# A graph layer in seven stages: update loads reshaped, VectorE work moved in the node phase, counts inverted once

### What does this kernel compute?

```python
xn = layernorm(x)
# graph part
e   = relu(concat([xn[src], edge_attr]) @ W1 + b1) @ W2 + b2
agg = segment_sum(e, dst) / maximum(count(dst), 1)[:, None]
g   = layernorm(relu(concat([xn, agg, u]) @ W3 + b3) @ W4 + b4 + xn) * gamma + beta
# second order linear attention, 8 heads of 32
q, k, v = split(xn @ Wqkv.T + bqkv)
y = 0.5 * einsum(qn, qn, kv_mod) + s**2 * einsum(qn, kv) + s**4 * vsum   # kv_mod[i,j,e] = sum_n kn_i kn_j v_e
x = x + g + (y[1:] / y[0]) @ Wproj.T + bproj
# 16 experts, the two best of each node
x = x + layernorm(z + moe(z)) * gamma2 + beta2,  z = layernorm(x)
```

### Which lines change?

Node phase: the bias b1 comes in through a third matmul of one row, and ScalarE copies `proj` out in place of VectorE's add; the keys' far product goes from VectorE to GpSimd; the load of x is issued one tile earlier. The store of the last tile's `proj`, and of the last tile's output in the combining stage, is split into 48 and 5 rows.

Update phase: the loads of a unit are cut into transfers with the partitions as their first dimension; `head_a` is loaded as soon as its products are made, `head_b` has a semaphore for each half. The counts are moved to 25 partitions, inverted once, and a matmul with one column of the identity spreads a tile's inverse over the partitions. z is scaled ahead of the next tile's `spread`, and centred ahead of `head`.

```diff
+def row_parts(r):
+    return [(0, P)] if r == P else [(0, EVEN), (EVEN, LAST)]      # EVEN = LAST // 16 * 16
...
 # node phase, GpSimd
+                    pool.wait_ge(k_ready, t + 1)
+                    if known(t, 1):
+                        pool.wait_ge(q_far, t)
+                    nc.gpsimd.tensor_tensor(kv[p][0:r, :, FAR:FAR + HQ], kv[p][0:r, :, 0:HQ], kv[p][0:r, :, HQ:HD], ALU.mult).then_inc(far_ready, 1)
                     pool.wait_ge(q_scaled, t + 1)
+                    pool.wait_ge(far_ready, t + 1)
...
 # node phase, sync
-                    ahead = t + 2 if not isinstance(t, int) or t + 2 < NT else None
-                    if ahead is not None:
-                        n = LAST if isinstance(t, int) and t == NT - 3 else P
-                        sp.dma_start(x_in[p][0:n, :], x_d[bass.ds(ahead * P, n), :]).then_inc(x_loaded[p], 16)
                     sp.dma_start(d["xn"][bass.ds(t * P, r), :], xn[p][0:r, :]).then_inc(xn_stored[p], 16)
+                    if known_before(t, NT - 3):
+                        n = LAST if isinstance(t, int) and t == NT - 4 else P
+                        sp.wait_ge(xn_ready, t + 2)
+                        sp.dma_start(x_in[1 - p][0:n, :], x_d[bass.ds((t + 3) * P, n), :]).then_inc(x_loaded[1 - p], 16)
...
 # node phase, VectorE
-                    dve.wait_ge(p_done, t + 1)
-                    if known(t, 2):
-                        dve.wait_ge(p_stored[p], 16 * i)
-                    nc.vector.tensor_tensor(proj[p][0:r, :], ps_p[0:r, :], b1_all[0:r, :], ALU.add).then_inc(p_ready, 1)
...
-                    nc.vector.tensor_tensor(kv[p][0:r, :, FAR:FAR + HQ], kv[p][0:r, :, 0:HQ], kv[p][0:r, :, HQ:HD], ALU.mult).then_inc(far_ready, 1)
...
 # node phase, ScalarE (between the norm and the copy of the keys) and TensorE
+                    nc.scalar.activation(proj[p][0:r, :], ps_p[0:r, :], ACT.Copy).then_inc(p_ready, 1)
...
+                    nc.tensor.matmul(ps_p[0:r, :], c["ones"][0:1, 0:r], b1_row[:, :], start=False, stop=True).then_inc(p_done, 1)
...
 # update phase, sync
-                def load_unit(g):
...
-                        for half in range(2):
-                            sp.dma_start(to, bass.AP(tensor=qT_d.tensor, offset=features(LINES - 1, j, h, g), ap=[[row, HD], [LINES * row, FB], [1, n]])).then_inc(head_in[p], 16)
-                        sp.dma_start(to, bass.AP(tensor=qT_d.tensor, offset=features(0, j, h, g), ap=[[row, LINES], [row, HD], [1, n]])).then_inc(head_in[p], 16)
-                    sp.dma_start(plain[p][:, 0:w], bass.AP(tensor=qT_d.tensor, offset=features(0, j, 0, g), ap=[[WIDE, PER], [row, HD], [1, w]])).then_inc(tail_in[p], 16)
-                    for k in range(2):
-                        sp.dma_start(tail[p][:, k, 0:w], bass.AP(tensor=qT_d.tensor, offset=features(0, j + k, 0, g), ap=[[WIDE, 2], [row, TW], [1, w]])).then_inc(tail_in[p], 16)
+                def load_a(g):
+                    for h, n in lanes_of(g):
+                        for line in range(LINES):
+                            sp.dma_start(to, bass.AP(tensor=qT_d.tensor, offset=features(line, j, h, g), ap=[[row, HD], [1, n]])).then_inc(a_in[p], 16)
+                def load_b(g):
+                    for k in range(2):
+                        for h, n in lanes_of(g):
+                            for half in range(2):
+                                sp.dma_start(to, bass.AP(tensor=qT_d.tensor, offset=features(LINES - 1 + 2 * k * LINES, j, h, g),
+                                                         ap=[[row, HD], [LINES * row, 2], [1, n]])).then_inc(b_in[p][k], 16)
+                def load_tail(g):
+                    for h in range(PER):
+                        sp.dma_start(plain[p][h * HD:(h + 1) * HD, 0:w], bass.AP(tensor=qT_d.tensor, offset=at, ap=[[row, HD], [1, w]])).then_inc(tail_in[p], 16)
+                        sp.dma_start(tail[p][half:half + TW, k, 0:w], bass.AP(tensor=qT_d.tensor, offset=at, ap=[[row, TW], [1, w]])).then_inc(tail_in[p], 16)
...
+                    if t + 2 < NU + 2:
+                        sp.wait_ge(s["heads_made"], 2 * t + 2)
+                        load_a(t + 2)
...
 # update phase, TensorE, in aggregate(t)
+                    pe.wait_ge(s["inverse_made"], 1)
+                    nc.tensor.matmul(ps_inv[:, 0:r], c["ident"][0:NT, t:t + 1].to_broadcast([NT, P]), counts[:, 0:r], start=True, stop=True).then_inc(s["agg_done"], 1)
...
 # update phase, ScalarE
-                    spread(t + 1, 0)
-                    spread(t + 1, 1)
                     if f is not None:
                         root2(f)
                         scale_z(f)
+                    spread(t + 1, 0)
+                    spread(t + 1, 1)
...
 # update phase, VectorE
-                    link(nc.vector.tensor_scalar(cnt[:, 0:r], c["acc"][:, FB, t * P:t * P + r], 1.0, None, ALU.max))
-                    link(nc.vector.reciprocal(cnt[:, 0:r], cnt[:, 0:r]))
...
-                    nc.vector.tensor_tensor(aggT[t % 2][:, 0:r], aggT[t % 2][:, 0:r], cnt[:, 0:r], ALU.mult).then_inc(s["agg_ready"], 1)
+                    nc.vector.tensor_tensor(aggT[t % 2][:, 0:r], aggT[t % 2][:, 0:r], ps_inv[:, 0:r], ALU.mult).then_inc(s["agg_ready"], 1)
...
-                    head(t + 1, 0)
                     if f is not None:
                         centre_z(f)
+                    head(t + 1, 0)
```

More of the change, by code:

```diff
@@ L21 @@
 LAST = N - (NT - 1) * P
+EVEN = LAST // 16 * 16
 ET = E // P
@@ L90, in each_tile @@
     half = NT // 2
-    with eng.Fori(2, half - 1) as i:
+    with eng.Fori(2, half - 2) as i:
         body(2 * i, i, 0, P, P)
         body(2 * i + 1, i, 1, P, P)
+    body(NT - 5, half - 2, 0, P, P)
+    body(NT - 4, half - 2, 1, P, P)
     body(NT - 3, half - 1, 0, P, P)
@@ L285, in node_phase @@
         wqkv = l.sb("wqkv", [P, 2, 3 * D])
-        b1_all = l.sb("b1_all", [P, HID])
+        b1_row = l.sb("b1_row", [1, HID])
         bqk_all = l.sb("bqk_all", [P, 2 * D])
@@ L388, in _ @@
                 sp.dma_start(wqkv[:, :, :], a["wqkvT"].rearrange("(c k) f -> k c f", c=2)).then_inc(weights_in, 16)
-                sp.dma_start(b1_all[:, :], rows(a["b1"], P, HID)).then_inc(weights_in, 16)
+                sp.dma_start(b1_row[:, :], rows(a["b1"], 1, HID)).then_inc(weights_in, 16)
                 sp.dma_start(bqk_all[:, :], rows(a["bqkv"], P, 2 * D)).then_inc(weights_in, 16)
@@ L402, in body @@
                     sp.wait_ge(xn_ready, t + 1)
-                    ahead = t + 2 if not isinstance(t, int) or t + 2 < NT else None
-                    if ahead is not None:
-                        n = LAST if isinstance(t, int) and t == NT - 3 else P
-                        sp.dma_start(x_in[p][0:n, :], x_d[bass.ds(ahead * P, n), :]).then_inc(x_loaded[p], 16)
+                    if isinstance(t, int) and t == 0:
+                        sp.dma_start(x_in[0][:, :], x_d[2 * P:3 * P, :]).then_inc(x_loaded[0], 16)
                     sp.dma_start(d["xn"][bass.ds(t * P, r), :], xn[p][0:r, :]).then_inc(xn_stored[p], 16)
+                    if known_before(t, NT - 3):
+                        n = LAST if isinstance(t, int) and t == NT - 4 else P
+                        sp.wait_ge(xn_ready, t + 2)
+                        sp.dma_start(x_in[1 - p][0:n, :], x_d[bass.ds((t + 3) * P, n), :]).then_inc(x_loaded[1 - p], 16)
                     sp.wait_ge(xT_ready, t + 1)
@@ L411, in body @@
                     sp.wait_ge(p_ready, t + 1)
-                    sp.dma_start(d["proj"][bass.ds(t * P, r), :], proj[p][0:r, :]).then_inc(p_stored[p], 16)
+                    for r0, r1 in row_parts(r):
+                        sp.dma_start(d["proj"][bass.ds(t * P + r0, r1 - r0), :], proj[p][r0:r1, :]).then_inc(p_stored[p], 16)
                     if known(t, 1):
@@ L418, in _ @@
                 for p in range(2):
-                    for stored in (xn_stored, xT_stored, p_stored):
+                    for stored in (xn_stored, xT_stored):
                         sp.wait_ge(stored[p], 16 * ((NT + 1 - p) // 2))
+                    sp.wait_ge(p_stored[p], 16 * ((NT + 1 - p) // 2 + 1 - p))
                     sp.wait_ge(qT_stored[p], 32 * ((NT + 1 - p) // 2))
@@ L495, in keys @@
                     dve.wait_ge(k_ready, t + 1)
-                    nc.vector.tensor_tensor(kv[p][0:r, :, FAR:FAR + HQ], kv[p][0:r, :, 0:HQ], kv[p][0:r, :, HQ:HD], ALU.mult).then_inc(far_ready, 1)
                     dve.wait_ge(k_copied, t + 1)
                     products(nc, kv[p], feat[p], r).then_inc(feat_ready, 1)
-                    dve.wait_ge(far_ready, t + 1)
                     dve.wait_ge(feat_ready, t + 1)
@@ L562, in square, with copy_proj @@
                     nc.scalar.activation(sq[0:r, :, :], raw[0:r, :, :], ACT.Square).then_inc(sq_ready, 1)
+                def copy_proj(t, i, p, r):
+                    act.wait_ge(p_done, t + 1)
+                    if known(t, 2):
+                        act.wait_ge(p_stored[p], 16 * i)
```

(108 more changed lines are left out.)

### What did one profiled run look like?

How to read it: one execution, slowest core, us unless ns; L and a number is a source line. 1 busy time by engine, 2 the same in 40 slices (tenths; PEclk the granted TensorE clock), 3 DMA queues, 4 the chain that set the end, 5 groups by cost and what they waited for, 6 DMA issues and landing times. The chain is left out here.

```text
span 1763.2 us, 28399 instructions
## 1 busy us (share of the span) xinstructions
PE 1489.0 (84%) x8220; PEld 917.1 (52%) x8221; DVE 1072.8 (61%) x2198; ACT 679.1 (39%) x1446; POOL 658.3 (37%) x673
## 2 busy tenths in 40 slices
PE   5888885899999999998578888888878179999786
PEld 3334332333333333332467776777766079999632
DVE  4888884566666666665456667666666534444266
ACT  1545453444444444444234444444443023333232
POOL 3323223777777777775000000100001512222274
PEclk9999996999999999999789999899998579999955
DMA  3232323988888888885545555555552378222154
GB/s 93 75 104 85 103 82 101 326 263 260 263 260 262 263 262 261 264 260 168 133 114 139 138 147 151 145 143 138 139 144 61 116 248 284 68 71 71 52 155 133
DMA packets 158141, 288.53 MB, mean 164 GB/s; under 512 B 28520, under 2 KB 103517, under 8 KB 158061
## 3 DMA queue, kind: packets, MB, share of 16 engines
q1 hardware_dynamic: 106204, 147.03, 28.3%
q0 software_dynamic: 42640, 132.14, 23.6%
q10 hardware_dynamic: 9216, 8.39, 1.6%
HBM read 241.78 MB, written 45.69 MB: 163 GB/s over the span
## 5 line engine op out<-in xcount | busy, mean ns | idle before, releaser
L824 POOL DMA_INDIRECT e_hid<-proj_kept,n_src x416 | 396.0, 952 | 143.2 <-issue 136.8
L839 PE MATMUL e_ps_h<-n_w1b,e_attr 128*128 128x512 f32 x832 | 392.8, 611 | 26.0 <-DVE e_hid L921 13.7
L921 DVE TENSOR_TENSOR e_hid<-e_ps_h,e_hid 128x1024 f32<-128x1024 f32 x207 | 252.3, 1223 | 154.3 <-PE e_ps_h L839 98.9
L953 ACT ACTIVATE e_hid<-e_hid 128x1024 f32<-128x1024 f32 x207 | 218.6, 1056 | 297.9 <-DVE e_hid L921 293.7
L839 PEld LDWEIGHTS e_ps_h<-n_w1b,e_attr 128*128 128x128 f32 x832 | 148.4, 190 | 273.1 <-issue 170.9
L1690 POOL DMA_INDIRECT rows_kept<-u_z,u_row x50 | 50.1, 1002 | 488.2 <-DVE u_row L1606 467.1
L1491 DVE TENSOR_TENSOR u_head_b<-u_head_a,u_head_b 128x2048 f32<-128x2048 f32 (+1 forms) x52 | 112.0, 2158 | 120.6 <-ACT u_head_b L1387 120.5
L1958 ACT ACTIVATE m_hT<-m_ps_h,w_b 128x128 f32<-128x128 f32 x256 | 73.0, 368 | 200.0 <-PE m_ps_h L1919 200.0
L1201 PE MATMUL u_ps_h<-u_xT,v_w 128*128 128x128 f32 (+1 forms) x800 | 144.1, 310 | 1.2 <-DVE u_aggT L1482 1.2
L379 POOL TENSOR_TENSOR a_qs<-a_qs 128x128 f32<-128x128 f32 (+1 forms) x25 | 74.0, 2960 | 173.3 <-ACT a_qs L591 173.3
L1919 PEld LDWEIGHTS m_ps_h<-m_zT,m_w_tile 128*128 128x128 f32 x1024 | 127.5, 196 | 5.0 <-DVE m_zT L1986 1.8
(11 more groups left out here) (298 smaller groups left out, 2082.2 us busy)
## 6 DMA issues: line engine op xcount, KB each, us to landing
e_attr<-in_attrT SPq DMA_DIRECT2D x34, 768.0 KB, 6.1
u_head_b<-qT_kept SPq DMA_DIRECT2D x48, 512.0 KB
w_w<-in_ew SPq DMA_DIRECT2D x32, 512.0 KB, 5.6
u_head_a<-qT_kept SPq DMA_DIRECT2D x24, 512.0 KB
m_z<-rows_kept ACTq DMA_DIRECT2D x64, 128.0 KB, 2.1
outs_kept<-m_y POOLq DMA_DIRECT2D x64, 128.0 KB, 2.2
e_hid<-proj_kept,n_src POOLq DMA_INDIRECT x416, 3.8
proj_kept<-a_proj SPq DMA_DIRECT2D x24, 256.0 KB, 2.0
```

The costliest lines, as they stand in the source:

```text
L824: nc.gpsimd.indirect_dma_start(out=hid[slot][0:r, lane, :], out_offset=None, in_=d["proj"][:, :], in_offset=bass.IndirectOffsetOnAxis(ap=c ...
L839: last = nc.tensor.matmul(ps_h[j][0:r, lane % 2, :], attr[p][:, at:at + r], w1b[:, :], start=True, stop=True)
L921: last = nc.vector.tensor_tensor(hid[slot][:, 2 * j:2 * j + 2, :], ps_h[j][:, :, :], hid[slot][:, 2 * j:2 * j + 2, :], ALU.add)
L953: last = nc.scalar.activation(hid[slot][:, 2 * j:2 * j + 2, :], hid[slot][:, 2 * j:2 * j + 2, :], ACT.Relu)
```

### How fast was the old version?

| what | before |
| --- | --- |
| time, median of 3 runs | 1764.42 us (1762.07 to 1772.44) |
| profiled execution: its own time, its span | 1764.86 us, 1763.2 us |
| busy: TensorE, VectorE, ScalarE, GpSimd | 1489.0, 1072.8, 679.1, 658.3 us |
| node phase (132 to 176 us): TensorE, VectorE, ScalarE busy | 38.31, 38.82, 22.79 us, granted clock 1.00 |
| update phase (1000 to 1100 us): TensorE, VectorE, ScalarE busy | 85.69, 67.84, 43.30 us, granted clock 0.92, DMA share 0.53 |
| VectorE, the whole update phase: products of `head` (L1491) | 52 of 2.158 us in the mean |
| VectorE, update phase: reciprocal and maximum of the counts | 0.953 and 0.216 us in the mean |
| VectorE, node phase: proj add (L478), far product (L496) | 0.682 and 0.292 us in the mean |
| GpSimd, node phase: far product of the queries (L379) | 2.960 us in the mean |

### What happened to the run time?

Faster: a run takes 4.2% less time than it did.

The changed kernel takes 1691.2 us (median of 4 runs, 1690.34 to 1694.49) against 1764.56 us for the kernel before in the same comparison. The ratio is 0.9582, with a 95% interval of 0.9554 to 0.9609: 4.2% faster, 73 us.

A forecast was written before the change was run, and what follows sets the result against it. VectorE's update loop (some 16.4 us, TensorE about 16) was to set a 17.2 us period with waits, saving 67 us; node phase 0 to 5 us, ends 5 us more, counts 2 us back: 1694 us, range 1662 to 1726.

The forecast's parts named there:

- The node phase gives 0 to 5 us of the 25 us that leave VectorE: Node phase, 25 tiles: VectorE loses the proj add and far product, some 25 us together; only 0 to 5 us gained.
- The update period falls from 20 to 17.2 us: Update phase: the period of 19.98 us becomes 17.2 us with waits, 2.8 us less, 67 us over 24 tiles.
- VectorE's loop: Update phase: 10.7 us from start of z to y_raw plus 5.7 us to the next start of z, some 16.4 us.
- the allowance for waits: Update phase: unnamed waits that take the period from VectorE's some 16.4 us to the 17.2 us forecast.
- TensorE's share of the loop: Update phase: TensorE, with one small matmul more, needs about 16 us per tile at full clock.
- The loads land earlier: Update phase: even loads land earlier, where ScalarE idled 2.99 us per tile for head loads; no separate gain given.
- The other outcome that the forecast named: Update phase: 16 head loads per unit keep queue or transfers busier, about 1785 us; slower by over 1% had chance 0.02.
- z ahead of the copies frees TensorE: Update phase: z scaled ahead of the copies, so TensorE no longer waits for z behind the second layer; no separate size.
- VectorE drops 1.2 us of inversion per tile: Update phase: VectorE loses 1.2 us of inversion per tile, counted within its loop of some 16.4 us.
- The ends: 5 us more from first loads and split stores, 2 us back for the counts: Faster first loads and evenly split last stores may give 5 us; the counts' round trip takes 2 us back.

### Why was the prediction right?

The forecast was 1694 us in a range of 1662 to 1726, and the kernel took 1691.2. The main cause is the shape of the update phase's query loads, cut with 32 or 64 rows as their first dimension where `head_a`, `plain` and `tail` had 4, 4 and 2. With all those loads put back in the changed kernel, in shape and time, it took 1765.2 us, with an update period (from one tile's `y_raw` to the next) of 19.93 us against 19.89 us before and 17.33 us with the whole change. With these shapes alone put back it took 1829.97 us. With the new loads alone in the kernel before it took 1655.5 us, ratio 0.9343.

*The node phase gives 0 to 5 us of the 25 us that leave VectorE.* Right: 3.4 us. VectorE lost the proj add and the far product, and stands idle instead. From the timeline of the changed kernel in that phase:

```profile
150.02 0.62 ACT L573 ACTIVATE a_sq<-a_raw 128x512 f32<-128x512 f32 x1
...
150.67 0.69 DVE L495 TENSOR_REDUCE a_ssq<-a_sq 128x16 f32<-128x512 f32 x1 [1.26 <-ACT a_sq L573]
...
153.22 4.43 DVE L739 TENSOR_TENSOR a_feat<-a_kv 128x4096 f32<-128x4096 f32 x1 [0.44 <-ACT a_kv L605]
```

The two waits, 1.26 us for the square and 0.44 us for the copy of the keys, are those that the forecast named; the next `ssq` starts 9.69 us later, against a mean of 9.82 us before. The forecast rested on reading which engine's work ends last, and not on VectorE's busy time.

*The update period falls from 20 to 17.2 us.* Right in size: 17.33 us. VectorE's loop was put at 10.7 us from the start of z to `y_raw` and 5.7 us from there to the next start of z, with 0.8 us for waits; the two measured 10.42 and 6.92. The second was 1.2 us short: TensorE's first attention matmul waits 1.19 us for VectorE's division, and VectorE then waits 1.24 us for the projection. That the allowance for waits covered it was luck, for the wait was not named. TensorE's share of the loop, put at 16 us, was right: with the copies put back ahead of z it is busy all the time, and the period is 16.18 us.

*The loads land earlier.* Right, but only half of the reason was seen. The forecast has evenly cut loads land earlier; it does not count what the old ones did to their queue. The trace before had it: the sync queue was held 21.17 us in the 21.62 us of one unit, 12.22 us of it at issuing two tail loads whose first dimension is 2. The other outcome that the forecast named, 1785 us if 16 loads per unit keep the queue busier, did not come: a queue without free time was the state of the kernel before, and with more and better cut loads it stood free for 3.68 us in the tile that was read.

*z ahead of the copies frees TensorE.* Wrong as a gain. TensorE's wait for z is gone, but it is gone with the old order too: it came from copies that were late themselves. With the loads in time the copies could start at once, and behind z they start 2.3 us later than they could, so VectorE waits 2.70 us for the first. With the old order and all else changed the kernel took 1661.84 us: the new order costs 28 us by the periods (24 times 17.33 less 16.18), 29 us by the medians and 35 us by the ratios to the kernel before, which took 1764.56 us in one comparison and 1770.64 us in the other.

*VectorE drops 1.2 us of inversion per tile.* Worth nothing in the sum. With the inversion put back per tile the kernel took 1692.56 us. Its period is 17.64 us, so 0.31 us of the 1.2 us are gained in a tile, 7.4 us in 24; the rest would fit into the 1.24 us in which VectorE waits for the projection. The single inversion loses that gain at the start of the phase: from the last addition to `acc` to the first `y_raw` it takes 38.3 us, without it 30.5 us. The forecast had 2 us for that. There the loads stand behind the counts' transfers in the queue; TensorE waits, and its next matmuls are slow:

```profile
847.12 0.62 PE L1248 MATMUL u_ps_h<-u_xT,v_w 128*128 128x128 f32 x4
...
851.47 1.22 PE L1281 MATMUL u_ps_yd<-u_plain,n_gram 128*128 128x256 f32 x2 [3.51 <-DMA u_tail<-qT_kept]
852.48 1.06 PE L1248 MATMUL u_ps_h<-u_xT,v_w 128*128 128x128 f32 x4
```

*The ends: 5 us more from first loads and split stores, 2 us back for the counts.* Near. By the first `y_raw` 8.3 us are gained, 4.5 of them already at the edge phase's first gather, which is 3.8 us for the start of the update phase, and 2.3 us come behind the start of the last add.

So the total was right because the loop's 10.7 us fit the order of the change (10.42 us measured with the copies behind z, 8.48 us with the copies ahead), and by the luck of the allowance; what the parts of the change are worth was not right. The loads are worth 115 us by themselves (1770.64 to 1655.5 us), where the forecast had 67 us for the whole update phase, and the new order, taken for a gain, gives some 30 us back. The single inversion costs a further 10 to 14 us where the phase is bound by TensorE: with the old order 1661.84 us (ratio 0.9384), and with the inversion per tile besides 1647.5 us (ratio 0.9325).

### What carries over to other kernels?

When a load is late, add up how long its queue is held, not only how long it flies: here the issues filled 21.17 of 21.62 us, and a few transfers with a first dimension of 2 or 4 held up all that stood behind them. When a wait is cured at its root, test again every reordering made to hide it, alone: here the one undone gave some 30 us. Work taken off an engine pays only where that engine ends last: VectorE lost 0.97 us per tile in the node phase and 1.17 us in the update phase, and the tiles became 0.14 and 0.31 us shorter.

### What did the runs show of the hardware?

GpSimd's product of 128 values per partition took 0.46 us when it started ahead of VectorE's large product, and 3.07 us when it started within it; it then ended 0.30 us behind VectorE's 4.43 us instruction (which ran from 153.22 to 157.65 us):

```profile
152.85 0.46 POOL L387 TENSOR_TENSOR a_kv<-a_kv 128x128 f32<-128x128 f32 x1 [4.59 <-DVE a_kv L506]
...
154.88 3.07 POOL L392 TENSOR_TENSOR a_qs<-a_qs 128x128 f32<-128x128 f32 x1 [1.57 <-ACT a_qs L609]
```

The Trainium skill, "SBUF — State Buffer", section "Who interferes with whom", says that a VectorE instruction with two inputs in that memory and a GpSimd instruction that reads it block each other, the later one for the whole of the earlier. The second row agrees; the first, which started earlier than VectorE's product, shows no wait.

A DMA issue row of the sync queue is not always the short cost of issuing. A tail load of 64 KB with 64 rows as its first dimension took 0.47 us to issue; one of 128 KB with 2, behind loads with 4, took 5.6 us in the median from 950 to 1200 us (2.2 to 10.2 us), and the store behind it 3.50 us instead of 0.58 us.

At the start of the update phase after the change, four matmuls of the first layer took 0.62 us just ahead of a wait of 3.51 us, and 1.06 us just behind it. The granted clock was 0.66 in the stretch from 843 to 859 us, a mean between the lower level (1.2 GHz) and the upper (2.4 GHz), and 1.00 in the steady stretch from 950 to 1200 us, where no wait of TensorE's matmuls was longer than 1.4 us. Before the change they waited up to 3.7 us for z in that stretch, and the granted clock was 0.92.
